# Second batch's self-attention as one block of 32 heads, with the first query half's positions computed beside the second half's heads

**Trace summary.** The page is one execution under the profiler, slowest core; times in us unless marked ns, Lnnn a source line. Parts: engine busy times, 40 slices in busy tenths (PEclk is TensorE's granted clock), DMA queues, the critical chain, the costliest instruction groups (busy, mean ns, idle before and its releaser), DMA issues. The chain is left out here.

```text
span 3995.1 us, 39407 instructions
## 1 busy us (share of the span) xinstructions
PE 3472.3 (87%) x13568; PEld 1853.4 (46%) x13568; DVE 2311.7 (58%) x3962; ACT 1343.9 (34%) x1694; POOL 1376.1 (34%) x1381
## 2 busy tenths in 40 slices
PE   8999699999899899959999988998949736796976
PEld 6777433333478633333333337784323213343444
DVE  4442465666453365557888847666857844654542
ACT  2111055555420055513555553102515403241332
POOL 1111000000000000016566660775434777777740
PEclk9999799999999999978999998998979968898987
DMA  6554512221241221134344424425325345222210
GB/s 198 156 160 126 114 32 48 48 43 22 84 148 42 67 86 47 28 84 99 85 100 93 86 53 169 139 85 150 93 68 133 101 114 127 75 56 81 53 49 14
DMA packets 337823, 355.08 MB, mean 89 GB/s; under 512 B 207904, under 2 KB 215008, under 8 KB 337264
## 3 DMA queue, kind: packets, MB, share of 16 engines
q1 hardware_dynamic: 269232, 210.17, 20.0%
q0 software_dynamic: 55168, 136.70, 12.6%
q10 hardware_dynamic: 13248, 5.95, 0.6%
HBM read 255.91 MB, written 96.76 MB: 88 GB/s over the span
## 5 line engine op out<-in xcount | busy, mean ns | idle before, releaser
L518 POOL DMA_INDIRECT smp_rows<-table,smp_idx x1280 | 1295.2, 1012 | 1136.6 <-issue 446.2
L1189 DVE TENSOR_REDUCE cross_mx<-cross_ps_a 128x1 f32<-128x512 f32 x1024 | 659.6, 686 | 293.0 <-PE cross_ps_a L1080 284.1
L1159 ACT ACTIVATE cross_p<-cross_ps_b 128x1024 f32<-128x1024 f32 x512 | 524.3, 1024 | 500.6 <-PE cross_ps_b L1104 497.5
L1090 PE MATMUL cross_ps_o<-cross_p,cross_v 128*33 128x512 f32 x2048 | 540.7, 606 | 0.3
L1080 PE MATMUL cross_ps_a<-cross_kst,cross_qst 96*128 96x512 f32 x1024 | 366.2, 435 | 63.7 <-DVE cross_oT L1244 51.5
L1104 PE MATMUL cross_ps_b<-cross_qst,cross_kst 97*128 97x512 f32 x1024 | 372.8, 445 | 4.8 <-PE cross_ps_o L1090 4.8
L1104 PEld LDWEIGHTS cross_ps_b<-cross_qst,cross_kst 97*128 97x128 f32 x1024 | 155.4, 189 | 386.7 <-issue 384.4
L743 POOL IOTA self_pos_i<- 128x640 int32 x1 | 1.6, 1621 | 943.6 <-POOLq L86 943.6
L1080 PEld LDWEIGHTS cross_ps_a<-cross_kst,cross_qst 96*128 96x128 f32 x1024 | 201.5, 197 | 183.8 <-DVE cross_mx L1189 87.2
L1189 DVE TENSOR_REDUCE self_mx<-self_ps_a 128x1 f32<-128x512 f32 x256 | 164.9, 686 | 105.5 <-PE self_ps_a L1080 103.5
L1159 ACT ACTIVATE self_p<-self_ps_b 128x1024 f32<-128x1024 f32 x128 | 131.1, 1024 | 115.0 <-PE self_ps_b L1104 113.4
(11 more groups left out here) (465 smaller groups left out, 5665.7 us busy)
## 6 DMA issues: line engine op xcount, KB each, us to landing
smp_rows<-table,smp_idx POOLq DMA_INDIRECT x1280
table<-proj_kv POOLq DMA_DIRECT2D x32, 512.0 KB, 8.8
cross_kst<-k_hi SPq DMA_DIRECT2D x64, 256.0 KB, 4.9
moe_raw<-in_L_ffn_W_experts SPq DMA_DIRECT2D x16, 1024.0 KB, 5.7
v<-proj_vo POOLq DMA_DIRECT2D x8, 1056.0 KB, 5.8
cross_v<-v SPq DMA_DIRECT2D x32, 264.0 KB, 6.5
proj_x<-in_ctxT SPq DMA_DIRECT2D x8, 1024.0 KB
k_hi<-proj_kh POOLq DMA_DIRECT2D x8, 1024.0 KB, 4.8
```

The costliest lines, as they stand in the source:

```text
L518: pool.indirect_dma_start(self.rows[u][:, s, :], None, table, bass.IndirectOffsetOnAxis(self.idx[u][:, s:s + 1], 0)).then_inc(self.gathere ...
L1090: mm = pe.matmul(ps_o[u % 2][64 * i:64 * i + V1, :], v[u][:, s if KT == 1 else 2 * s + i, :], p[s % PR][:, i * HALF:(i + 1) * HALF], start ...
L1159: act.activation(p[s % PR][:, :], ps_b[s % 2][:, :], ACT.Exp, scale=SCALE).then_inc(exp_done[s % 2], 1)
L1189: dve.tensor_reduce(mx[:, a, i:i + 1], ps_a[i][:, :], X, ALU.max).then_inc(a_free[i], 1)
```

**Starting point.**

- time, median of 3 runs: 3990.76 us (3990.43 to 3992.02)
- profiled execution: 3996.88 us, span 3995.1 us
- TensorE busy: 3472.3 us (87%)
- VectorE busy: 2311.7 us (58%)
- ScalarE busy: 1343.9 us (34%)
- GpSimd busy: 1376.1 us (34%), of which 1280 gathers 1295.2 us
- chain that ended last: TensorE 11% of the span, VectorE 3%

**Computes.**

```python
x = x + attn_out + moe_out                       # layer 0: self-attention over 1024 tokens, experts beside it
q   = layernorm(x) @ Wq.T + bq                   # layer 1: "positions"
off = q @ Woff.T + boff                          # 5 per head and token
ix  = (mod(ref + off + loc, length) / (T - 1) * 2 * T - 1) / 2
i0, dx = floor(ix), ix - floor(ix)
sk = 0.5 * ((1 - dx) * K[i0] + dx * K[i0 + 1])   # gathered rows; sv from V in the same way
ctx = softmax(q . sk) @ sv                       # "samples"
x = x + ctx @ Wo.T + bo
x = x + layernorm(sigmoid(moe(sigmoid(x @ W_enc) @ W_s2c) @ W_c2s) @ W_dec)   # the last stage
```

**Modification.** Both query halves of the second batch go through one block of 32 heads. The first half's positions are cut into small pieces, the riders, which TensorE, ScalarE and VectorE do between the steps of heads 16 to 27, in three goes of 1, 1 and 2 tiles, with the score banks (ps_a) as their PSUM; the second half's positions stay in the tail. In every attention block TensorE waits for each head buffer's row of ones by itself instead of for all presets. Four halves (13 to 16) are summed beside the heads where there were six, half 17 in the tail, and 18 to 31 in the last stage. The last stage takes its groups in the order 0, 4, 8, 12, 14, 15 with 4, 4, 4, 2, 1, 1 tiles instead of 0, 8, 4, 12, 15 with 4, 4, 4, 3, 1; its sums of the second batch have six tiles of buffer instead of four.

```diff
+    RIDE = ((0, 1), (1, 1), (2, 2))
+    def __init__(self, t, x_part, owns, mask, wqT, bq, woffT, boff, ident, x2, qp_dram, idx_dram, wt_dram, batch,
+                 smp=None, done=(), first=None, groups=(TT,), beside=None):
+        self.beside, self.before = beside or {}, len(self.RIDE) if beside else 0
+        part = 1 if beside else 0
...
+    def ride_store(self, sp, g):
+        xd = self.x2.rearrange("(n p) d -> p n d", p=P)
+        qd, idd, wd = (d.rearrange("(n p) d -> p n d", p=P) for d in self.drams)
+        first, nt = self.RIDE[g]
+        here, there = slice(first, first + nt), slice(self.T0 - TT + first, self.T0 - TT + first + nt)
+        places = slice(first * NS, (first + nt) * NS)
+        saved = self.saved if g + 1 == self.before else self.saved_early
+        sp.wait_ge(self.x2_done, g + 1)
+        sp.dma_start(xd[:, there, :], self.xa[:, here, :]).then_inc(saved, 16)
+        sp.wait_ge(self.qp_done, g + 1)
+        sp.dma_start(qd[:, there, :], self.qp[:, here, :]).then_inc(saved, 16)
+        sp.wait_ge(self.idx_done, g + 1)
+        sp.dma_start(idd[:, there, :], self.idx[:, places].rearrange("p (n s) -> p n s", n=nt)).then_inc(saved, 16)
+        sp.dma_start(wd[:, there, :], self.wt[:, places, :].rearrange("p (n s) a -> p n (s a)", n=nt)).then_inc(saved, 16)
+        if g + 1 == self.before:
+            sp.wait_ge(self.saved_early, 16 * 4 * (self.before - 1))
+            sp.wait_ge(self.saved, 16 * 4)
+            xs = self.x_part.rearrange("(n p) d -> p n d", p=P)
+            sp.dma_start(self.xa[:, :, :], xs[:, self.T0:self.T0 + self.NT, :]).then_inc(self.x_in, 16)
     def store(self, sp):
         xd = self.x2.rearrange("(n p) d -> p n d", p=P)
...
+    def ride_tensor(self, pe, kind, g):
+        first, nt = self.RIDE[g]
+        if kind == "T":
+            pe.wait_ge(self.ln_done, g + 1)
+            pe.wait_ge(self.w_in, 64)
+        elif kind == "U":
+            pe.wait_ge(self.qp_done, g + 1)
+        else:
+            pe.wait_ge(self.turned, 2 * first + nt * (2 if kind == "O" else 1))
+        for i, (bank, full, free, count) in enumerate(self.uses[kind, g]):
+            n = first + i
+            r = slice(n * P, (n + 1) * P)
+            pe.wait_ge(free, count)
+            if kind in "TU":
+                src = self.ln if kind == "T" else self.qp
+                for c in range(C):
+                    mm = pe.transpose(bank[:, c * P:(c + 1) * P], src[:, n, c * P:(c + 1) * P], self.ident[:, :])
+            elif kind == "Q":
+                for c in range(C):
+                    mm = pe.matmul(bank[:, :], self.xT[:, c, r], self.w_q[:, c, :], start=(c == 0), stop=(c == C - 1))
+            else:
+                for c in range(C):
+                    mm = pe.matmul(bank[:, 0:NS], self.xT[:, c, r], self.w_off[:, c, :], start=(c == 0), stop=(c == C - 1))
+            mm.then_inc(full, 1)
+    def ride_scalar(self, act, kind, g):
+        first, nt = self.RIDE[g]
+        for i, (bank, full, free, count) in enumerate(self.uses[kind, g]):
+            r = slice((first + i) * P, (first + i + 1) * P)
+            act.wait_ge(full, count + 1)
+            act.copy(self.xT[:, :, r], bank[:, :].rearrange("p (c n) -> p c n", c=C)).then_inc(free, 1)
+            act.wait_ge(free, count + 1)
+            act.sem_inc(self.turned, 1)
+    def ride_vector(self, dve, kind, g):
+        first, nt = self.RIDE[g]
+        tiles, mine = slice(first, first + nt), slice(first * NS, (first + nt) * NS)
+        steps = self.steps
+        steps.eng = dve
+        go = lambda ins: (steps.did(ins), steps.settle())
+        xa, own, ln = self.xa[:, tiles, :], self.own_first[:, tiles, :], self.ln[:, tiles, :]
+        mv = self.mv[:, 0:nt, :]
+        var, half, y, sq = (self.rstd[:, i, 0:nt] for i in range(4))
+        if kind == "L0":
+            if g == 0:
+                dve.wait_ge(self.x_in, 16)
+            for n in range(nt):
+                steps.did(dve.tensor_tensor(xa[:, n, :], xa[:, n, :], own[:, n, :], ALU.add))
+            steps.settle()
+            dve.sem_inc(self.x2_done, 1)
+            for n in range(nt):
+                steps.did(dve.bn_stats(self.stats[:, n, :], xa[:, n, :]))
+        elif kind == "L1":
+            steps.settle()
+            for n in range(nt):
+                steps.did(dve.bn_aggr(mv[:, n, :], self.stats[:, n, :]))
+            steps.settle()
+            go(dve.tensor_scalar(var, mv[:, :, 1], EPS, None, ALU.add))
+            steps.did(dve.tensor_scalar(y.bitcast(I32), var.bitcast(I32), 1, None, ALU.logical_shift_right))
+            go(dve.tensor_scalar(half, var, -0.5, None, ALU.mult))
+            go(dve.tensor_scalar(y.bitcast(I32), y.bitcast(I32), -1.0, float(0x5F3759DF), ALU.mult, ALU.add))
+        elif kind == "L2":
+            for _ in range(3):
+                go(dve.tensor_tensor(sq, y, y, ALU.mult))
+                go(dve.tensor_tensor(sq, sq, half, ALU.mult))
+                go(dve.scalar_tensor_tensor(out=y, in0=sq, scalar=1.5, in1=y, op0=ALU.add, op1=ALU.mult))
+        elif kind == "L3":
+            for n in range(nt):
+                steps.did(dve.tensor_scalar(ln[:, n, :], xa[:, n, :], mv[:, n, 0:1], y[:, n:n + 1], ALU.subtract, ALU.mult))
+            steps.settle()
+            dve.sem_inc(self.ln_done, 1)
+        elif kind == "Q":
+            for i, (bank, full, free, count) in enumerate(self.uses[kind, g]):
+                dve.wait_ge(full, count + 1)
+                dve.tensor_tensor(self.qp[:, first + i, :], bank[:, :], self.bq_r[:, :], ALU.add).then_inc(free, 1)
+            for bank, full, free, count in self.uses[kind, g]:
+                dve.wait_ge(free, count + 1)
+            dve.sem_inc(self.qp_done, 1)
+        elif kind == "O":
+            for i, (bank, full, free, count) in enumerate(self.uses[kind, g]):
+                dve.wait_ge(full, count + 1)
+                n = first + i
+                dve.tensor_tensor(self.at[:, n * NS:(n + 1) * NS], bank[:, 0:NS], self.boff_r[:, :], ALU.add).then_inc(free, 1)
+            for bank, full, free, count in self.uses[kind, g]:
+                dve.wait_ge(free, count + 1)
+        else:
+            self.places(dve, mine, int(kind[1]))
+            if kind == "P6":
+                dve.sem_inc(self.idx_done, 1)
+                if g == 0 and self.first is not None:
+                    self.smp.take(dve, self.first, self.idx, self.wt, self.qp)
+                if g + 1 == self.before:
+                    go(dve.tensor_scalar(self.pos[:, :], self.pos[:, :], float(TT * P), None, ALU.add))
+    def places(self, dve, mine, part):
+        length, neg_length, inv_length = (n[:, 0:1] for n in (self.length, self.neg_length, self.inv_length))
+        at, whole, frac, flag, whole_i = (n[:, mine] for n in (self.at, self.whole, self.frac, self.flag, self.whole_i))
+        steps = self.steps
+        steps.eng = dve
+        go = lambda ins: (steps.did(ins), steps.settle())
+        def floor(src, dst):
+            go(dve.tensor_copy(whole_i, src))
+            go(dve.tensor_copy(dst, whole_i))
+            go(dve.tensor_tensor(flag, dst, src, ALU.is_gt))
+            go(dve.tensor_tensor(dst, dst, flag, ALU.subtract))
...
+        if part == 0:
+            go(dve.tensor_tensor(at, at, self.pos[:, mine], ALU.add))
+            go(dve.tensor_scalar(frac, at, inv_length, None, ALU.mult))
+        elif part == 1:
+            floor(frac, whole)
+        elif part == 2:
+            go(dve.scalar_tensor_tensor(out=at, in0=whole, scalar=neg_length, in1=at, op0=ALU.mult, op1=ALU.add))
+            go(dve.tensor_scalar(flag, at, inv_length, 1.0, ALU.mult, ALU.is_ge))
+            go(dve.scalar_tensor_tensor(out=at, in0=flag, scalar=neg_length, in1=at, op0=ALU.mult, op1=ALU.add))
...
+        riders = then.beside if then else {}
+        extras = [[], []]
+        if riders:
+            then.uses = {}
+        for (n, s), mine in sorted(riders.items()):
+            for kind, g in mine:
+                if kind in "TQUO":
+                    ahead, a = units[s][-1]
+                    assert n + ahead < NH
+                    then.uses[kind, g] = []
+                    for i in range(then.RIDE[g][1]):
+                        extras[i].append((n + ahead) * (NA + 1) + a)
+                        then.uses[kind, g].append((ps_a[i], a_full[i], a_free[i], extras[i][-1] + len(extras[i])))
+        def uses_ahead(i, n, a):
+            index = n * (NA + 1) + a
+            return index + sum(e < index for e in extras[i]) if riders else index
...
+            if riders:
+                after = then.stores_after
+                for n in range(NH):
+                    store(None, None, n % HU, n // HU)
+                    if n + HU < NH:
+                        b, half = runs[(n + HU) // H]
+                        load(b, (n + HU) % H, n % HU, half)
+                    if n in after:
+                        then.ride_store(sp, after[n])
...
```

(129 more changed lines are left out.)

105 lines of the change are left out of this document (55 added, 50 removed).

**Effect.** The kernel now needs 0.67% more time.

The changed kernel takes 4016.11 us (median of 5 runs, 4010.87 to 4024.96) against 3990.76 us (median of 5, 3987.00 to 3997.51): a ratio of 1.0067, 95% interval 1.0055 to 1.0079. It is slower by about 25 us. The profiled executions are 4014.3 and 3995.1 us long, so the traces differ by 19.2 us.

The account below looks back on a forecast made before the run. TensorE bounds the heads; nothing is full between the two blocks. From 3991 us, 78 off for the last stage's earlier start, 50 added for its growth, a little off for thinner sampling: 3960 us, range 3922 to 3992.

Parts of the forecast that it names:

- The first term: Last stage starts 78 us earlier: 60 us gained between the blocks, some 8 of low clock, 10 from block starts.
- The second: Last stage grows by 50 us: its three-tile group, about 115 us, becomes groups of two (93) and one (72).
- near the end of the path: Last stage: gathers, ending inside 3840 to 3860 us, can shift earlier by little; no separate size given.
- The gap between the two blocks: Between the two blocks' heads nothing is full; the change removes some 91 us, all on the path.
- The positions' work beside the heads: About 25 us of TensorE's tail work now stands between heads, with score-bank hand-overs: 30 us given back.
- Sampling beside the heads: Thinner sampling beside the heads takes a little off the forecast time; no size given.
- 10 us from the shorter start of each attention block: TensorE no longer waits for all four memsets of ones: 3.6 us a block, longer in two cross blocks.
- The sentence on the other side: Slower if riders' hand-overs and VectorE's chains cost 80 us, not 30, and the stage awaits gathers: about 4015; slower 0.15.

**Why the prediction was wrong.**

It forecast 3960 us, a gain of 31 us; the change costs 25 us. The main cause: the last stage now takes its last four tiles in groups of 2, 1 and 1 instead of 3 and 1, and waits there for gathered rows. It takes 746.9 us instead of 684.9: in the traces 62 us are lost there, against 43 us by which it starts earlier. Behind this stand the gathers, as two more halves (a half is 40 gathers of rows for 8 heads of a tile, and VectorE's sums of them) now come behind the heads instead of beside them: counted from the stage's first addition, the last gather is issued 648 us in instead of 540.

The forecast's sum had the stage start 78 us earlier and last 50 us longer. The first term is the one that failed most: 35 us of it did not come. The second was 12 us too small. (The traces lie 19 us apart, the medians 25; that makes 6 us more.)

**What the last stage loses.** The forecast's 50 us were for the groups, as three tiles in one group became groups of two and of one. It called the gathers near the end of the path and gave them no price.

- The first three groups, of four tiles each, take 490.5 us instead of 493.6. Nothing is lost there.
- The groups of two tiles and of one take 88.2 and 98.3 us where the group of three took 120.6: 66 us more, which is all of the loss.
- Of these, 48 us are the split itself. With half of the gathers of halves 20 to 31 left out VectorE waited for no rows in the stage, and the two groups still took 88.3 and 80.6 us. The forecast's 50 us were right for that.
- The other 18 us are waits for gathered rows in the group of one tile, which samples halves 30 and 31. This is the term that the forecast put at nothing. (The whole stage gave back 12.6 us without these waits, as other groups took 5 us longer in that run.)

The split isn't a free choice. With full gathers and three tiles in one group the kernel took 4043.0 us, 27 us more than the changed one: halves 28 and 29 had to be sampled a group earlier, and VectorE waited 82 us for rows. With half of the gathers left out as well, three tiles in one group became the faster grouping (3981.6 instead of 4001.5 us), so it is the late gathers that ask for the split. Even then the last stage took 711.0 us, 26 us more than before: 31 us in the first three groups, which sampled eleven halves instead of nine, less 5 us in the last one. That moving the two halves back beside the heads would give back the 62 us is argued, not shown: no run did so.

**What the block gives.** The forecast had the last stage start 78 us earlier; it started 43 us earlier. Step by step:

- The gap between the two blocks, 91 us by the forecast and 8 more for its low clock: that mechanism was right, 15 us too large. From the first exponential of the first 16 heads' last one to that of the next head it took 95.2 us and now takes 11.6, a gain of 84 us.
- The positions' work beside the heads, 30 us by the forecast: mis-sized. Heads 16 to 27 take 175.3 us where they took 134.4, so 41 us. TensorE is busy for 150 instead of 122 us there, so its own work is 29 us of it; the rest is time in which it waits. With the query products done twice, 13.7 us of added work came out as 10.8 us. The 41 us are a net figure: beside these heads there were 45 pieces of VectorE's sums before, and there are 10 now.
- Sampling beside the heads was to be thinner, a small gain: wrong sign. Heads 1 to 14 take 163.9 us instead of 151.0, a loss of 13 us. The same three halves are summed there, but at five places a head instead of four, so these heads hold 67 pieces of sums instead of 58; before, the rest stood at head 15, against the gap. And the memsets of ones, now done in head 0, have moved VectorE's preparation of the positions from head 0 into head 1, which alone takes 16.6 us instead of 10.6. So 6 of the 13 us stand there, and no run parts the two causes.
- 10 us from the shorter start of each attention block: nothing of it reached this block, whose first exponential came 9.4 us later. The first row maximum of the first cross block came 3 us sooner (456.5 instead of 459.4 us), but the second cross block took 565.1 us from its first exponential to its last instead of 558.0. In six other kernels, which leave it as it is and differ from the changed one further on, that took 560.8 to 561.1 us, and this block's first exponential came between 2744.6 and 2752.2 us. So part of the offset wavers; its cause is open.
- The tail, for which the forecast had nothing, gave 21 us. The last indices are stored 62 us behind the last exponential instead of 73, and the last stage's first load follows 18 us later instead of 25. In both kernels that load comes 6 to 9 us behind the last gather that GpSimd issues in the block, at 3224.9 us (before: 3266.7).

With 1 us from the last four heads this adds up: 84 - 41 - 13 + 1 - 9 + 21 = 43 us.

The two stretches of heads, in slices, kernel before (first block, gap, heads 16 to 27 of the second):
```profile
2756.00:2918.00 162.00, 150.50 (x590) 55.16 (x588) 132.68 (x254) 89.28 (x123) 57.67 (x58) 0.98 0.33 81
2918.00:3003.00 85.00, 36.38 (x118) 19.74 (x119) 44.22 (x125) 5.94 (x19) 38.85 (x41) 0.67 0.39 99
3003.00:3137.00 134.00, 121.72 (x472) 46.07 (x471) 105.58 (x199) 69.49 (x96) 74.66 (x76) 0.96 0.47 125
```
Kernel after (heads 1 to 15, heads 16 to 27):
```profile
2765.00:2941.00 176.00, 154.74 (x603) 57.50 (x602) 145.47 (x272) 88.56 (x123) 57.59 (x58) 0.99 0.37 87
2941.00:3117.00 176.00, 150.30 (x578) 61.90 (x577) 116.82 (x298) 75.85 (x106) 78.06 (x82) 0.93 0.37 90
```
TensorE's waits, total and times, kernel before, heads 1 to 15, then heads 16 to 27:
```profile
PE self1a_ps_a L1080 <- DVE self1a_mx L1189: 2.0, 1, 2.0
...
PE self1b_ps_a L1080 <- DVE self1b_mx L1189: 5.3, 7, 0.9
PE self1b_ps_a L1070 <- DVE self1b_negm L1193: 3.1, 1, 3.1
```
Kernel after:
```profile
PE self_ps_a L1259 <- DVE self_mx L1376: 13.4, 15, 3.1
...
PE self_ps_a L1248 <- DVE self_negm L1380: 11.7, 9, 2.4
PE self_ps_a L1259 <- DVE self_mx L1376: 4.9, 6, 1.7
```
In heads 1 to 15 TensorE waits 13.4 us for VectorE's row maxima where it waited 2.0; 3.1 us of that stand in head 1. In heads 16 to 27 the wait for negm, the negated row maxima, grows from 3.1 to 11.7 us. So VectorE's added work holds TensorE up in the first stretch: the denser sums, and the preparation in head 1.

**The sentence on the other side** named about 4015 us, by riders (the pieces of the positions' work between the heads) that cost 80 us and a stage that waits for gathers. The time came out, but partly by luck: the riders cost 41 us, and the waits for gathers 18; the rest are the terms above.

**Theories that fell.** That the start of half 18 sets the end: with half 16 summed three heads earlier it came 31 us earlier, and the kernel gained only 10 us (4005.9 us), of which 8.6 us lie ahead of the block, where nothing was edited. Half 19 then waited for half 17, which is summed in the tail, and the last stage took 746.4 us as before. That the gathers alone are the fault: with half of them left out the kernel still took 4001.5 us.

The Trainium skill, in DMA: Bandwidth & Descriptors, section Issuing engine by pattern, gives indirect transfers to GpSimd. This trace agrees, as all 1280 gathers stand on GpSimd. Most of them are 1.26 us apart (0.95 us each and 0.30 us before it), and the 40 of a half took 51 to 56 us in the last stage wherever GpSimd did not wait.

**What to carry to other kernels.**

When work moves from a gap to beside other work, follow what it feeds. Here the first gathers of the second batch came 44 us later, and the queue of gathers, which took 51 to 56 us to a half, did not make that up: its end came 65 us later. Two buffers tie such a queue to the place where the half before the last is summed, so the schedule of the sums sets the start of transfers two steps on: half 18 came 31 us earlier when half 16 was summed three heads earlier. An engine that is already busy takes new work at most of its price: TensorE, busy for 17 of 20 us in heads 16 to 27, took 10.8 us longer for 13.7 us of added products. What there is to win is the idle time of the gap, less that price. And price what you call near the end of the path: 18 us of waits stood there at nothing.

**What the runs showed of the hardware.**

A group of one tile doesn't take a quarter of the time of a group of four: the last one takes 70 us at a granted clock of 0.66 of full speed, the third group, of four tiles, 154 us at 0.91. In the fifth group, where TensorE was busy for 57.78 of 98 us, the clock was 0.65 of full speed, so most of the time at the lower of its two levels (0.5 of full speed, as in the gap of the kernel before); with half of the gathers, and so without the waits for rows, it came to 0.69 only. The Trainium skill, in TensorE: Matmul & The Clock Gate, section HAM oscillation, tells of a matmul kernel with few rows whose TensorE falls back to the low clock at each wait for a DMA. The lone-tile groups here agree as far as the clock goes, with 0.65 and 0.66 against 0.91, but not in the waits: the last group has no gathers to wait for, and the fifth one stayed at 0.69 without them.
